# TensorE's second half of each head pair in longer stretches, and the maxima transposed into the bank of the weighed values

## The diff under test

```diff
             def maxima(g):
-                to = take(0, by=(rows_ready, g + 1))
+                if g > 0:
+                    pe.wait_ge(av_free, 2 * g - 1)
                 pe.wait_ge(mx_ready, g + 1)
-                nc.tensor.transpose(to[0:2 * TILES, 0:P], mxs[:, g % 2, 2, :], at["ident"]).then_inc(full_act, 1)
+                nc.tensor.transpose(half1[0][0:2 * TILES, 0:P], mxs[:, g % 2, 2, :], at["ident"]).then_inc(full_act, 1)
...
             def pair(g):
-                for kt in range(TILES):
-                    if kt == TILES - 1 and g + 1 < ALL:
-                        for c in (1, 0):
-                            scores(g + 1, 0, c)
-                    visits(g + 2, VISITS_BEFORE.get(kt, ()))
-                    if kt + 1 < TILES:
-                        for c in ((1, 0) if kt + 1 < 4 else (1,)):
-                            scores(g, kt + 1, c)
-                    for n in VISITS_BEHIND.get(kt, ()):
-                        visits(g + (1 if n >= EARLY_VISITS else 2), (n,))
-                    if kt == VALUES_AT and g + 1 < ALL:
-                        values(g + 1)
-                    for c in range(kt // 4, CHUNKS):
+                for kt in range(4):
+                    for c in ((1, 0) if kt + 1 < 4 else (1,)):
+                        scores(g, kt + 1, c)
+                    visits(g + 1, (EARLY_VISITS + kt,))
+                    for c in range(CHUNKS):
                         weigh(g, kt, c)
...
-                    if kt == TURN_MAXIMA and g + 1 < ALL:
-                        maxima(g + 1)
+
+                visits(g + 2, (0,))
+                scores(g, 5, 1)
+                if g + 1 < ALL:
+                    values(g + 1)
+                    maxima(g + 1)
+                visits(g + 2, (1,))
+                scores(g, 6, 1)
+                visits(g + 2, (2,))
+                for kt in (4, 5):
+                    weigh(g, kt, 1)
+                visits(g + 2, (3,))
+                scores(g, 7, 1)
+                visits(g + 2, (4,))
+                if g + 1 < ALL:
+                    for c in (1, 0):
+                        scores(g + 1, 0, c)
+                for kt in (6, 7):
+                    weigh(g, kt, 1)
...
             def minus_maxima(g):
...
-                nc.scalar.mul(mrows[0:2 * TILES, :], bank[0][0:2 * TILES, 0:P], -1.0).then_inc(rows_ready, 1)
+                nc.scalar.mul(mrows[0:2 * TILES, :], half1[0][0:2 * TILES, 0:P], -1.0).then_inc(rows_ready, 1)
```

More of the change, by code:

```diff
@@ L73 @@
 EARLY_VISITS = 5
-VISITS_BEFORE = {4: (0,), 5: (1,), 6: (3,)}
-VISITS_BEHIND = {0: (5,), 1: (6,), 2: (7,), 3: (8,), 5: (2,), 6: (4,)}
 ON_SCORES = (0, 1, 3)
-VALUES_AT, TURN_MAXIMA, TURN_X = 4, 4, 2
+VALUES_AT, TURN_X = 4, 2
 TURN_ORDER = [(0, 0), (0, 1), (1, 0), (1, 1), (2, 0), (2, 1), (0, 2), (0, 3), (1, 2), (1, 3), (2, 2), (2, 3)]
```

## The program it belongs to

```python
q = jnp.einsum('btd,od->bto', x, wq)      # k and v likewise
q, k = apply_rotary_emb(q, cos, sin), apply_rotary_emb(k, cos, sin)
scores = jnp.einsum('bhid,bhjd->bhij', q, k) * scale
scores = jnp.where(causal, scores, -jnp.inf)
probs = jax.nn.softmax(scores, axis=-1)
out = jnp.einsum('bhij,bhjd->bhid', probs, v)
```

## Where the time went without the edit

| | |
|---|---|
| median of three runs | 1602.64 us |
| the profiled execution | 1606.91 us, span of the slowest core (core 2) 1605.1 us |
| cores | 1591.7 to 1605.1 us, mean granted TensorE clock 0.936 to 0.946 of full speed |
| TensorE matmuls busy | 1391.6 us (87%) |
| VectorE busy | 1140.8 us (71%) |
| GpSimd busy | 933.4 us (58%) |
| ScalarE busy | 669.1 us (42%) |
| 500 to 650 us, all first attention | of 150 us: TensorE 144.21, VectorE 124.10, GpSimd 117.64, ScalarE 73.84 busy; granted clock 0.99 |
| 650 to 800 us, all first attention | of 150 us: TensorE 135.07, VectorE 117.47, GpSimd 99.72, ScalarE 58.93 busy; granted clock 0.96 |

### One profiled run, no edit

The page is one execution under the profiler, slowest core; times in us unless marked ns, Lnnn a source line. Parts: engine busy times, 40 slices in busy tenths (PEclk is TensorE's granted clock), DMA queues, the critical chain, the costliest instruction groups (busy, mean ns, idle before and its releaser), DMA issues. The chain is left out here.

```text
span 1605.1 us, 27838 instructions; the slowest of 8 cores (1591.7 to 1605.1 us)
## 1 busy us (share of the span) xinstructions
PE 1391.6 (87%) x10568; PEld 795.4 (50%) x10568; DVE 1140.8 (71%) x1954; ACT 669.1 (42%) x918; POOL 933.4 (58%) x717
## 2 busy tenths in 40 slices
PE   3699989999989999998899999999687678998296
PEld 2355545556544555554455555455365344555165
DVE  4788878877787888778888877883367867563523
ACT  1145534553344455334345533455211335665032
POOL 2178867886666788666678866788424434330000
PEclk8699999999998999999899999999799778999688
DMA  3001000110000010000001000001030000000000
GB/s 109 4 7 38 20 20 20 29 30 20 20 20 20 20 38 20 20 20 20 20 20 39 20 20 20 20 22 44 27 126 22 1 1 1 1 1 2 0 1 8
DMA packets 19973, 36.38 MB, mean 23 GB/s; under 512 B 3904, under 2 KB 13824, under 8 KB 19456
## 3 DMA queue, kind: packets, MB, share of 16 engines
q1 hardware_dynamic: 19840, 34.59, 7.5%
HBM read 33.50 MB, written 0.52 MB: 21 GB/s over the span
## 5 line engine op out<-in xcount | busy, mean ns | idle before, releaser
L1213 POOL TENSOR_TENSOR area<-area 128x640 f32<-128x640 f32 (+5 forms) x256 | 335.6, 1337 | 7.9 <-ACT area L996 7.9
L996 ACT ACTIVATE area<-st 128x1024 f32<-128x1024 f32 (+3 forms) x256 | 200.3, 809 | 232.0 <-PE st L536 157.6
L536 PE MATMUL st<-ops 64*128 64x512 f32 (+3 forms) x2304 | 280.5, 362 | 5.3 <-ACT p_more L996 2.6
L1439 DVE TENSOR_REDUCE mxs<-ms 128x2 f32<-128x1024 f32 (+3 forms) x283 | 237.1, 866 | 42.4 <-PE ms L503 36.6
L536 PEld LDWEIGHTS st<-ops 64*128 64x128 f32 x2304 | 193.6, 188 | 144.9 <-issue 105.9
L1335 DVE TENSOR_TENSOR extra<-ms,area 128x1024 f32<-128x1024 f32 x128 | 153.6, 1220 | 88.2 <-PE ms L474 88.2
L560 PE MATMUL av<-area 128*64 128x512 f32 (+3 forms) x1024 | 203.1, 503 | 2.5 <-ACT area L996 2.5
L1183 POOL TENSOR_TENSOR rstd<-var,neghalf 128x8 f32<-128x8 f32 (+3 forms) x34 | 49.7, 1462 | 256.8 <-DVE var L1352 256.7
L1213 POOL TENSOR_TENSOR area<-area,p_more 128x768 f32<-128x768 f32 (+3 forms) x128 | 171.8, 1363 | 5.7 <-ACT p_more L996 5.6
L1439 DVE TENSOR_REDUCE mxs<-st 128x2 f32<-128x1024 f32 (+2 forms) x101 | 120.9, 1201 | 58.8 <-PE st L503 53.9
L474 PE MATMUL ms<-xT,w 128*128 128x512 f32 x256 | 147.6, 685 | 3.7 <-ACT xT L943 1.7
(11 more groups left out here) (180 smaller groups left out, 2418.7 us busy)
## 6 DMA issues: line engine op xcount, KB each, us to landing
area<-inverse SPq DMA_DIRECT2D x64, 256.0 KB, 3.9
area<-wmoe SPq DMA_DIRECT2D x8, 514.0 KB, 11.3
w<-wl SPq DMA_DIRECT2D x32, 128.0 KB, 2.1
w<-wl SPq DMA_DIRECT2D x32, 64.0 KB, 1.9
rows<-area SPq DMA_DIRECT2D x128, 2.0 KB
area<-late SPq DMA_DIRECT2D x1, 1622.5 KB, 8.6
x_all<-x_in SPq DMA_DIRECT2D x1, 1536.0 KB, 13.9
area<-rope SPq DMA_DIRECT2D x1, 1024.0 KB, 10.0
```

Source lines behind the costliest of these rows:

```text
L536: last[h] = nc.tensor.matmul(st_pair[c][:, h, a - c * CH:CH], k[r], q[r, a:z], start=(kt == 0 and n == 0), stop=(n == len(products) - 1), ...
L996: nc.scalar.activation(p0[(TILES * g + kt) % SPARE][:, :, a:z], st_pair[c][:, :, a - c * CH:CH], ACT.Exp, scale=SCALE0).then_inc(exps, 1)
L1213: done = nc.gpsimd.tensor_tensor(total[:, cols], total[:, cols], this[:, cols], ALU.add)
L1439: last = nc.vector.tensor_reduce(columns[:, c if i >= 4 else 2, :, i], source[:, :, off:off + width], AX.X, ALU.max)
```

## Forecast, written ahead of the run

TensorE was taken to bound the second half of a pair. Savings of 0.17 and 0.26 us, less the new wait net of the removed one, left about 0.33 us per pair, 0.3 x 32 = 10 us: 1593 us, range 1582 to 1606.

## On the chip

New time over old: 0.9919, so faster.

The kernel after takes 1590.51 us (median of four runs, 1588.86 to 1591.10). The ratio to the kernel before is 0.9919 with a 95% interval of 0.9899 to 0.9938, so it is 13 us (10 to 16 us) faster. In some executions the cores of one die run at a lower granted clock and take longer; every median and ratio here leaves these out.

A forecast was written before the change was run, and what follows sets the result against it.

The forecast's parts named there:

- TensorE's saving passes to the period: Second half of a pair: TensorE is packed and VectorE ends waiting for it, so its saving shortens each of 32 pairs.
- The fixed part of a stretch of weighings: Weighings on TensorE: each separate stretch costs about 0.17 us whatever its width; joining steps 4 and 5 saves one.
- The wait that goes away: Before visit 4: TensorE's wait of 0.20 us for VectorE disappears.
- The new wait for the exponentials of step 7: Next pair's scores: without step 6's weighing in between, they wait 0.3 us for ScalarE, 0.2 us of it replacing visit 4's wait.
- the join of steps 6 and 7: Last weighings of a pair: joining them saves a fixed part and a turn to whole columns, 0.26 us.
- the turn of 0.09 us: Visit followed by a weighing: turning to whole columns makes it 0.43 us instead of 0.34 us, 0.09 us more.
- the other bank brings nothing: Maxima in the other bank: removes a dependence but no work; TensorE did not stand still for it.

## Afterwards

### Why the prediction was right, and where it was not

**The main cause.** The kernel is 13 us faster because TensorE's second half of a pair takes 9.57 us (values 1.89, rest 7.68) instead of 10.00 us, in each of 31 pairs; the first half of a plain pair stays at 20.60 us. The gain comes from joining the weighings of steps 4 and 5 behind visit 2, with the maxima ahead. With that alone, and steps 6 and 7 left apart, the second half took 9.30 us and the kernel 1582.8 us, by the ratio 20.5 us less than before. Per pair the largest term is the wait of visit 4 for VectorE, 0.40 us. Visit 4 needs the banks of visit 2, and VectorE reads visit 1 and then visit 2, 1.2 us each. Both now come 1.1 us earlier (visit 2 3.04 us instead of 4.14 us behind the start of the values), since the weighing of step 4 no longer stands ahead of them, so VectorE has read visit 2 when visit 4 wants its banks. With the maxima moved but the weighing of step 4 left ahead of visit 1, this wait stayed (31 times, 6.6 us). The other two terms are 0.16 us for one stretch of weighings fewer (1.81 to 1.65 us for both steps) and 0.09 us at the end of the values, which maxima follow instead of a weighing of 64 columns.

**That TensorE's saving passes to the period: right.** The forecast took TensorE as the bound of the second half. The first half of a plain pair did not change by 0.01 us, and the saving of 0.43 us times 31 pairs gives 13.2 us against 13.0 us measured.

**The fixed part of a stretch of weighings, 0.17 us: right.** It was 0.16 us for steps 4 and 5, and 0.16 us again with only steps 6 and 7 joined (8.00 to 7.84 us). The Trainium skill, TensorEngine Tiling (Array Packing), Key Properties, states that a change of tiling mode, not of the tile alone, drains TensorE; by that rule every stretch fewer saves something, and these two measurements agree. No run here separates such a drain from what else the start of a stretch may cost. But the number of stretches does not order the kernels: with steps 4 and 5 joined ahead of visit 1 there is one stretch fewer than before too, and the kernel took 1618.8 us.

**The wait that goes away, put at 0.20 us: mis-sized.** The forecast took the idle time in the bracket of visit 4. From start to start the wait was worth 0.40 us (0.75 us from the scores of step 7 to visit 4 before, 0.35 us after). The forecast's own estimate could have shown most of it: it let visit 4 start near 505.7 us without the wait, 0.3 us ahead of its row at 506.01 us. The Trainium skill, Perfetto Trace Analysis, Tensor Engine Instruction, says that the end of a TensorE instruction is estimated and not observed; the trace agrees in that rows of TensorE overlap. In the kernel after, visit 4 starts without a wait at 498.00 us, 0.20 us ahead of the end that the profile gives for the row before it (497.98 + 0.22 us). A bracket counts from such an end, and so it was short by these 0.20 us.

**The new wait for the exponentials of step 7, put at 0.3 us: right in kind, mis-sized.** The trace shows 0.36 us idle. From start to start it is 0.50 us: 0.84 us from visit 4 to the next scores, where a visit that scores follow takes 0.34 us without a wait. The forecast let the scores start as soon as ScalarE is done; they start 0.15 us behind that (498.69 to 498.84 us), and 0.14 and 0.15 us behind it in two of the experiments. Each of the two waits was put 0.2 us too low, and one is taken off the other, so the net of 0.1 us came out as forecast (0.3 less 0.20 us there, 0.50 less 0.40 us in fact). That is luck.

**That the join of steps 6 and 7 brings the larger part, 0.26 us: wrong once the first join is there.** Alone it brings 0.16 us, since a small wait for ScalarE (0.11 us) takes the place of the turn of 0.09 us. On top of the first join it costs 0.28 us per pair (from visit 4 to the projections 3.80 us with it, 3.52 us without), for it takes away the weighing that hid ScalarE: 0.50 us lost, 0.16 us of the stretch and 0.07 us of the turn won. The forecast set the two waits against each other as one trade, but they belong to different joins. The first join removes the wait for VectorE; the second brings the one for ScalarE. That is why the full change gets 13 us of the 20 us. The wait is not cured by more visits in front either: with visit 3 moved behind the scores of step 7, 0.23 us were won and 0.21 us lost again, since the second chunk's scores then wait until VectorE has read visit 3 (1590.1 us).

**That the other bank brings nothing: right.** With the bank alone the kernel took 1602.1 us, ratio 0.9994 (0.9974 to 1.0014). The new place of the maxima, though, was not counted: it is worth 0.09 us per pair at the end of the values. With the place and the bank alone the kernel was 7 us faster (4.6 to 9.7 us), of which the second halves explain 3.5 us. The rest is open.

**Why the sum held.** The forecast saved 0.43 us (two stretches and a turn) and paid 0.1 us net for the waits, 0.33 us in all, which it rounded to 0.3 us and took 32 times where 31 pairs have it; 0.43 us were measured. In the pairs shown, the two stretches saved 0.16 us each, the turn of visit 4 0.09 us, the wait for VectorE 0.40 us and the values 0.09 us, and the wait for ScalarE cost 0.50 us. That makes 0.40 us, and this pair saved 9.98 - 9.59 = 0.39 us; the mean over all pairs is 0.43 us. So the stretches and the turn were as forecast, the errors in the two waits cancelled, and the 0.09 us at the values were missing. That the time came out within 3 us of the forecast says nothing for the split between the two joins, which was wrong.

### What to carry to other kernels

Work moved in an in-order queue is to be judged by what it covered. A weighing between two products that depend on each other through ScalarE hid a wait of 0.50 us, more than the 0.16 us that its stretch costs; a producer moved 1.1 us ahead of its reader's deadline was worth more than the turns it saved. Try the parts of a joined change one by one: here half of it beats the whole. And take waits of TensorE from start to start against a place where nothing waits, not from the idle time in its row.

### What the runs showed of the hardware

Short stretches on TensorE repeat to about 0.01 us over most pairs and cores: a visit of 512 keys takes 0.34 us when scores (64 rows) follow and 0.40 to 0.43 us when a weighing (64 columns) follows. The product of 16 columns for the maxima takes 0.20 to 0.21 us in front of a visit (64 rows) and of a weighing (64 columns) alike, and the values in front of it 1.89 us instead of 1.98 us. So a turn behind the maxima costs nothing that shows, and the same turn directly behind the values costs 0.09 us. Why was not tried.

Scores that wait for ScalarE started 0.14 to 0.15 us behind the end of its row, in the kernel after and in two experiments; visit 4 and the second chunk's scores, where they wait for VectorE, 0.14 us (505.87 to 506.01 us before, 501.55 to 501.69 us with visit 3 moved). It is not the same everywhere: with steps 4 and 5 joined ahead of visit 1, visit 3 started 0.05 us behind the end of the reading that it waits for.
